# Masking the exponentials on VectorE instead of the scores on TensorE, in the last four steps of a batch

**Profiler page.** How to read it: one execution, slowest core, us unless ns; L and a number is a source line. 1 busy time by engine, 2 the same in 40 slices (tenths; PEclk the granted TensorE clock), 3 DMA queues, 4 the chain that set the end, 5 groups by cost and what they waited for, 6 DMA issues and landing times. The chain is left out here.

```text
span 2459.4 us, 28328 instructions
## 1 busy us (share of the span) xinstructions
PE 1888.0 (77%) x9164; PEld 712.3 (29%) x9164; DVE 1389.4 (56%) x3176; ACT 1550.7 (63%) x2876; POOL 590.8 (24%) x738
## 2 busy tenths in 40 slices
PE   3834677778888789995834777878888789995997
PEld 2511122222322223333511222222322223333333
DVE  4506688677788780004416687778788770005445
ACT  1318888777677845662328888677788836663443
POOL 2603333333334000002613343334334000000000
PEclk9965688898899999997965687898899999997998
DMA  2782001100200000002881002000200000002002
GB/s 67 130 145 30 15 3 22 29 3 3 36 11 1 1 1 18 1 1 68 156 131 18 14 5 28 21 3 3 38 9 1 1 2 18 1 1 87 0 1 69
DMA packets 77565, 73.19 MB, mean 30 GB/s; under 512 B 6960, under 2 KB 74800, under 8 KB 77408
## 3 DMA queue, kind: packets, MB, share of 16 engines
q1 hardware_dynamic: 77408, 71.29, 15.4%
HBM read 45.52 MB, written 25.17 MB: 29 GB/s over the span
## 5 line engine op out<-in xcount | busy, mean ns | idle before, releaser
L821 ACT ACTIVATE prob<-ring 128x1024 f32<-128x1024 f32 (+3 forms) x640 | 552.3, 891 | 366.8 <-PE ring L953 366.2
L677 DVE CUSTOM_DVE_ANT_0 work<-ring,work 128x1024 bf16<-128x1024 f32 (+7 forms) x768 | 667.0, 909 | 163.0 <-PE ring L1014 159.6
L952 PE MATMUL ring<-Q,K 99*128 99x512 bf16 (+3 forms) x1280 | 465.2, 372 | 79.4 <-ACT prob L821 32.9
L1014 PE MATMUL ring<-K,Q 96*128 96x512 bf16 (+3 forms) x1280 | 376.0, 387 | 144.8 <-DVE mx L677 45.9
L953 PE MATMUL ring<-maskT,hide 128*128 128x512 fp8e4 (+3 forms) x1280 | 461.3, 369 | 0.0
L786 POOL TENSOR_TENSOR sc<-sc,relu 128x512 f32<-128x512 f32 (+3 forms) x234 | 262.6, 1122 | 477.9 <-DVE relu L666 356.6
L966 PE MATMUL pO<-prob,V 128*32 128x512 f32 (+3 forms) x2560 | 315.6, 568 | 19.3 <-ACT prob L821 19.3
L896 ACT ACTIVATE unread<-sc,small 128x256 fp8e4<-128x256 f32 (+14 forms) x240 | 301.2, 1255 | 7.8
L952 PEld LDWEIGHTS ring<-Q,K 99*128 99x128 bf16 x1280 | 130.9, 103 | 368.8 <-ACT prob L821 159.2
L1014 PEld LDWEIGHTS ring<-K,Q 96*128 96x128 bf16 x1280 | 93.9, 101 | 486.0 <-DVE mx L677 188.6
L942 PE MATMUL ring<-kiT,qi_t 64*128 64x512 f32 (+3 forms) x624 | 190.1, 693 | 42.9 <-DMA qi_t<-qi_scratch 18.6
(11 more groups left out here) (163 smaller groups left out, 2197.7 us busy)
## 6 DMA issues: line engine op xcount, KB each, us to landing
qk_parts<-stage SPq DMA_DIRECT2D x16, 768.0 KB, 7.6
K<-qk_parts SPq DMA_DIRECT2D x48, 256.0 KB, 11.2
Q<-qk_parts SPq DMA_DIRECT2D x48, 256.0 KB, 10.9
xn<-x_dram SPq DMA_DIRECT2D x8, 512.0 KB, 6.4
qi_scratch<-qi SPq DMA_DIRECT2D x8, 512.0 KB, 9.2
xg<-x_dram SPq DMA_DIRECT2D x8, 512.0 KB, 3.9
x_scratch<-xg SPq DMA_DIRECT2D x8, 512.0 KB, 2.9
x<-x_scratch SPq DMA_DIRECT2D x8, 512.0 KB, 5.6
```

Source lines behind the costliest of these rows:

```text
L677: dve.tensor_tensor_reduce(out=junk[:, c % 2, 0:w], in0=view(key, w), in1=bias[:, k * PW:k * PW + w], scale=1.0, scalar=-3.0e38, op0=ALU.a ...
L821: act.activation(prob[:, (2 * n + p) % 4, :, c0:GW], ring[slot][:, :, c0:GW], ACT.Exp, scale=float(DK) ** -0.5).then_inc(taken["exp"], 1)
L952: pe.matmul(r[:, a, c0:GW], K99[:, h, j * P:(j + 1) * P], Q99[st.side(g)][:, h, c0:GW], start=True, stop=False)
L1014: mm = pe.matmul(r[:, c // 512, 0:cw], Q99[st.side(g)][0:KR, h, t * P:(t + 1) * P], K99[0:KR, h, k * PW + c:k * PW + c + cw], start=True, ...
```

**Timings so far.**

- time, median of three runs: 2462.51 us (2442.62 to 2463.11)
- span of the profiled execution: 2459.4 us
- PE busy: 1888.0 us (77%)
- ACT busy: 1550.7 us (63%)
- DVE busy: 1389.4 us (56%)
- POOL busy: 590.8 us (24%)
- L952, score products: 465.2 us, 1280, mean 372 ns
- L953, mask products: 461.3 us, 1280 recorded, mean 369 ns
- L966, value products: 315.6 us, 2560, mean 568 ns
- L821, exponentials: 552.3 us, 640, mean 891 ns

**Reference program.**

```python
idx_scores = (jax.nn.relu(dots) * wi[:, :, :, None]).sum(axis=2)
masked_scores = jnp.where(causal[None], -jnp.inf, idx_scores)
_, top_idx = jax.lax.top_k(masked_scores, K)                    # K = 128
allow = jnp.zeros((b, s, s), dtype=bool).at[..., top_idx].set(True)
scores = jnp.einsum('bthd,bshd->bhts', q, k) / jnp.sqrt(jnp.float32(DK))
scores = jnp.where(allow[:, None], scores, -jnp.inf)
attn = jax.nn.softmax(scores, axis=-1)
out = jnp.einsum('bhts,bshd->bthd', attn, v).reshape(b, s, D)
return out @ w_o.T
```

**Change tried.** In steps 16 to 19, three of four pairs (all but pair 0 of the even chunks) lose the mask product. For them DVE waits for the exponential and sets hidden places of `prob` to zero with a predicated copy: 128 partitions by 2 heads by up to 512 queries, the mask's bytes as the flags (broadcast over the two heads), one zero as the source (broadcast). The value products of a chunk wait for its copies. The mask is written by ACT's Abs instead of Copy, and one more column of constants is set.

```diff
+    def by_vector(self, u, j, p):
+        return u >= NT and (2 * j + p) % 4 != 0
...
+        cleared_upto, c = {}, 0
+        for u, events in enumerate(st.plan):
+            for e in events:
+                if e[0] == "a":
+                    c += st.by_vector(u, *e[1:])
+                    cleared_upto[u, e[1], e[2]] = c
...
+                def clear_hidden(u, j, p):
+
+                    g, _ = st.attend(u)
+                    c0 = max(0, j - GT * g) * P
+                    dve.wait_ge(taken["exp"], st.slot[("exp", u, j, p)][1])
+                    hidden = maskT[st.side(g)][:, j, c0:GW].bitcast(mybir.dt.uint8).unsqueeze(1).to_broadcast([P, 2, GW - c0])
+                    dve.copy_predicated(prob[:, (2 * (chunks[u] + j) + p) % 4, :, c0:GW], hidden,
+                                        nothing[:, 0:1].unsqueeze(2).to_broadcast([P, 2, GW - c0])).then_inc(cleared, 1)
...
+                dve.memset(nothing[:], 0.0).then_inc(consts_set, 1)
+                dve.wait_ge(consts_set, 3)
...
+                        if e[0] == "a" and st.by_vector(u, *e[1:]):
+                            clear_hidden(u, *e[1:])
...
-                    act.activation(m[:, 0:i + 1, (u % GT) * P:(u % GT + 1) * P], v[:, 0:i + 1, :], ACT.Copy,
+                    act.activation(m[:, 0:i + 1, (u % GT) * P:(u % GT + 1) * P], v[:, 0:i + 1, :], ACT.Abs,
...
-                        pe.matmul(r[:, a, c0:GW], K99[:, h, j * P:(j + 1) * P], Q99[st.side(g)][:, h, c0:GW], start=True, stop=False)
-                        mm = pe.matmul(r[:, a, c0:GW], hide[:], maskT[st.side(g)][:, j, c0:GW], start=False, stop=True)
+                        late = st.by_vector(u, j, p)
+                        mm = pe.matmul(r[:, a, c0:GW], K99[:, h, j * P:(j + 1) * P], Q99[st.side(g)][:, h, c0:GW], start=True, stop=late)
+                        if not late:
+                            mm = pe.matmul(r[:, a, c0:GW], hide[:], maskT[st.side(g)][:, j, c0:GW], start=False, stop=True)
...
                     pe.wait_ge(taken["exp"], 2 * (n + 1))
+                    if cleared_upto[u, j, 1]:
+                        pe.wait_ge(cleared, cleared_upto[u, j, 1])
```

More of the change, by code:

```diff
@@ L457, in attention @@
         best = sb("best", [P, 16], FP32)
-        small = iter(range(24))
-        row = sb("small", [P, 24], FP32)
+        small = iter(range(25))
+        row = sb("small", [P, 25], FP32)
         def columns(n):
@@ L471, in attention @@
         one = columns(1)
+        nothing = columns(1)
         flag = sb("flag", [1, 1], mybir.dt.int32)
@@ L513, in attention @@
         weighted = sem("weighted")
+        cleared = sem("cleared")
         counted, ranged, pool_chain = sem("counted"), sem("ranged"), sem("pool_chain")
@@ L879, in count @@
                         act.wait_ge(causal_done, nth(u))
-                        act.wait_ge(consts_set, 3)
+                        act.wait_ge(consts_set, 4)
                     if k == COUNTS - 1 and u >= 1:
```

**Predicted.** PE bounds the attention-only steps before, a 5.34 us chain through the copy after. 58 rounds gaining 0.36 us give 21 us, less 7 us at step heads: 2462.5 - 14, about 2448 us, range 2415 to 2488 us.

**Outcome.** The edit cost 0.57% of the run time.

| | before | after |
|---|---|---|
| time, median of nine runs each | 2455.26 us (2442.62 to 2463.11) | 2471.15 us (2461.94 to 2476.82) |
| ratio to before, 95% interval | | 1.0057 (1.0036 to 1.0077) |
| span of the profiled execution | 2459.4 us | 2471.1 us |
| PE busy | 1888.0 us | 1822.9 us |
| DVE busy | 1389.4 us | 1601.8 us |

What follows compares the result with a forecast made beforehand.

Steps and rivals of the forecast that it cites:

- 58 x 0.36 = 21 us: Attention-only steps: 58 rounds of two chunks each gain 0.36 us, from 5.70 down to a chain of 5.34 us.
- 7 us at the heads of steps: Head of each attention-only step: DVE's normalising stands before a copy, put at 0.9 us each, 7 us lost.
- What bounds the steps: Attention-only steps: PE short before at 5.70 us a round; after, a 5.34 us chain through the copy exceeds PE's 4.38.
- The size of the chain: Per round: values 1.00, scores 1.08, two exponentials 1.94, copy 1.22, hand-overs about 0.1, together 5.34 us.
- How many rounds gain: The 8 attention-only steps: 116 chunks, narrow diagonal ones counted by width, make 58 rounds that each gain 0.36 us.
- The clock: PE in the attention-only steps: waits about a fifth of the time, yet its clock is expected to hold.
- The rival named in the prediction: DVE's copies: about 2.3 us each, 6.9 us a round, kernel near 2532 us; chance of slower by over 1% 0.23.

**Why the prediction was wrong.**

The forecast was 2448 us, 14 us below before; measured was 2471.15, 0.36% to 0.77% above before. The forecast started from a median of three runs, 2462.51 us; nine gave 2455.26, so by the medians the change itself came out some 30 us worse than forecast. The mechanism that it named is what the runs show; the step that failed is the sum, "58 x 0.36 = 21 us" of gain less 7 us at the heads of steps. In its place the traces of before and after show 7.7 us of gain in the middle of the steps and 21.9 us of loss at their heads and tails.

In what follows a chunk is a block of 128 keys and a round is two chunks. Each of the eight attention-only steps has a head (its first two chunks), five full rounds, and a tail (the last four chunks, at the diagonal, three of them narrower, up to the step's output).

**What bounds the steps.** Said: PE is short before; after the change a chain of values, scores, two exponentials and the copy, closing every round, is longer than PE's own work. Shown. The chain is 5.50 us a round in the trace after, with PE busy 38 of 50 us. With copies of half the length (0.73 in place of 1.30 us, the mask left out for half the queries) the round fell to 4.93 us, by one copy's saving. With the mask on DVE for the first pair of every chunk only, whose copy runs beside the second pair's exponential, the round fell to 4.80 us, PE's own work, and the kernel took 2415.41 us, ratio to before 0.9848.

**The size of the chain.** Said: 5.34 us with a copy of 1.22, 0.36 under the 5.70 of before. Measured: 5.50, with a copy of 1.30 us and hand-overs of 0.18 instead of 0.1. The gain of a round was half of what was forecast, 0.19 us. The copy's price had been taken from the only sum of 128x1024 in the trace before, 1222 ns; the copy took 1302 ns. In the section on the TRN2 errata of the Trainium skill's page "VectorE: DVE Perf Modes", an fp32 sum of two tensors of N elements takes (N + 151)/0.96 ns, an estimate of 1224 ns for 1024. The trace agrees for the sum, with its 1222 ns.

**How many rounds gain.** Said: 58, the chunks counted by width. Shown: only the 40 full rounds in the middle of the steps gain, 7.7 us together. Fill and drain lose by the same chain: the head takes 5.46 us instead of 4.59, since the first values have to wait for their copy, and the tail 8.22 instead of 7.61. Over 8 steps that is 7.0 and 4.9 us, more than the middle gains. Both follow the copy: with copies of half the length the two parts took 4.88 and 7.35 us. The forecast had charged 7 us to the heads, but to DVE's normalising, which was not in the way: it ended near 1021.2 in a step whose first copy began, behind its exponential, at 1023.14. That the chain's loss there is 7.0 us too is chance, and the whole loss of the heads was 17.0 us. For the tails the forecast had nothing.

**What was not seen.** In step 16 the sum that frees a ring buffer stood behind the step's first copy in DVE's program. Its data were written by 929.94, but it started only at 934.00, as that copy ended, and PE waited 4.03 us for the buffer. In the section "Engine vs sequencer instructions" of the Trainium skill's page "PSUM — Partial Sum Buffer" the queue of VectorE is strictly first in, first out. The trace agrees, by those two times. With the sum alone moved ahead of the copy the two steps 16 lost their extra 3.5 and 3.6 us, 7.1 us in all; part of that, by an estimate some 3 us, is the lower clock that came after the wait.

**The clock.** Said: TensorE's clock will hold, though PE waits about a fifth of the time. It held in the rounds (granted clock 1.00, with PE busy 22.24 of 27.51 us) but fell to 0.50 in four of the eight heads: in the two steps 16 after PE's wait of 4.03 us, and in two others after a wait of 1.69 us, where it cost 3.0 us. With the sum moved ahead it did not fall in step 16, but fell in two other heads again. With copies of half the length, and with copies for the first pair only, it fell in the steps 16 alone. What decides in which steps it falls was not tried.

The main cause, then: the copy lies in full in a chain of 5.50 us, so that taking 1.32 us of work a round off PE yields 0.19 us. That is 7.7 us in the middle of the steps, against 11.9 us lost by the same chain at heads and tails, 7.1 us by the order on DVE (with the clock that fell after its wait) and 3.0 us at the lower clock in two other heads: 14.2 us more in the two traces, where the medians differ by 15.9 us.

The rival named in the prediction, a copy of 2.3 us and a kernel at 2532 us, did not come: the copy took 1.30 us.

**What to carry to other kernels.**

Work moved from a full engine to an idle one lands in whatever chain joins them: add up the chain around one trip, and put the new operation where something else runs beside it (here behind the first exponential of a chunk, not the last), even if less work moves. Count the gain only over rounds in steady state, and price the fill and drain of each step by the new chain. Before adding a waiting instruction to an in-order engine, look at what stands behind it in its program and who needs that.

**What the runs showed of the hardware.**

The predicated copy (f32 data, byte flags and one f32 value, flags and value broadcast) took 1302 ns for 128x1024, 729 for 128x512, from which an estimate is about 1.12 ns an element and 156 ns besides; three in a row took 3.69 us, 1.23 each. From the end of the exponentials to the start of the copy that waits for them went 0.03 us, from the end of the copy to the start of the value products 0.15 us. With the change the granted clock fell to 0.50, the lower level, in both step heads where PE had waited 4.03 us and in two of the six where it had waited 1.69 us, and stood at 1.00 in the middle of the steps, where PE was busy 22.24 of 27.51 us.
